# Mamba and MoE block on one core: dt, B and C from one 96-column product, B and C turned by four transpositions

### What does this kernel compute?

```python
dBC = xc @ W_x.T                                   # [16, 512, 64 + 16 + 16]
delta = dBC[..., :64]
Bm = dBC[..., 64:64 + 16]
Cm = dBC[..., 64 + 16:]
delta = softplus(delta @ W_dt.T + b_dt)
deltaA = exp(delta[..., None] * A)
BX = delta[..., None] * Bm[:, :, None, :] * xc[..., None]
hs = scan over time of h = deltaA * h + BX         # [16, 512, 512, 16]
y = einsum('bldn,bln->bld', hs, Cm) + Dp * xc
```

### What does the change do?

The 32 columns of B and C join the stationary operand of `DT_IN`, which now makes 96 rows; one copy brings all 96 rows to `dt_raw`; and one piece (49) turns rows 64 to 95 of `dt_raw` by four transpositions of 32 x 128 into the place where the sixteen matmuls had written. The four `BC_IN` pieces are gone. The copy of a sequence also waits until the transpositions of the one before are done, and the transposing piece waits for that copy.

```diff
-        dt_raw = sb("dt_raw", [DTR, T])
+        dt_raw = sb("dt_raw", [DTR + 2 * NS, T])
...
+        pe_passed = sem("pe_passed")
...
-        BC_IN = (47, 49, 51, 53)
+        BC_IN = 49
...
                     if begun(DC * s):
                         act.wait_ge(dt_done, DC * s)
+                        act.wait_ge(bc_done, s)
                     act.wait_ge(dtr_done, s + 1)
-                    nc.scalar.activation(dt_raw[:, :], side[0:DTR, 0], ACT.Copy).then_inc(dt_raw_ready, 1)
+                    nc.scalar.activation(dt_raw[:, :], side[0:DTR + 2 * NS, 0], ACT.Copy).then_inc(dt_raw_ready, 1)
...
-                    last = mm(side[0:DTR, 0], w_x[:, c, 0:DTR], xc[:, par, c], c == 0, c == DC - 1)
+                    last = mm(side[0:DTR + 2 * NS, 0], w_x[:, c], xc[:, par, c], c == 0, c == DC - 1)
...
-                if q in BC_IN:
-                    j = BC_IN.index(q)
+                if q == BC_IN:
                     if begun(2 * (s - 1)):
                         pe.wait_ge(o_ready, 2 * (s - 1))
-                    elif j == 0:
+                    else:
                         pe.wait_ge(xn_t_ready, MC * (s + 1))
-                    for c in range(DC):
-                        last = mm(side[:, 1, j * 2 * NS:(j + 1) * 2 * NS], xc[:, par, c, j * P:(j + 1) * P],
-                                  w_x[:, c, DTR:DTR + 2 * NS], c == 0, c == DC - 1)
-                    if j == TT - 1:
-                        last.then_inc(bc_done, 1)
+                    pe.wait_ge(dt_raw_ready, s + 1)
+                    pass_waits(pe, pe_passed)
+                    for j in range(TT):
+                        last = nc.tensor.transpose(side[:, 1, j * 2 * NS:(j + 1) * 2 * NS],
+                                                   dt_raw[DTR:DTR + 2 * NS, j * P:(j + 1) * P],
+                                                   ident[DTR:DTR + 2 * NS, DTR:DTR + 2 * NS])
+                    last.then_inc(bc_done, 1)
...
-                    mm(side[:, 0], w_dt[:, c * P:(c + 1) * P], dt_raw[:, :], True, True).then_inc(dt_done, 1)
+                    mm(side[:, 0], w_dt[:, c * P:(c + 1) * P], dt_raw[0:DTR, :], True, True).then_inc(dt_done, 1)
```

### Where does the old version spend its time?

The page is one execution under the profiler, slowest core; times in us unless marked ns, Lnnn a source line. Parts: engine busy times, 40 slices in busy tenths (PEclk is TensorE's granted clock), DMA queues, the critical chain, the costliest instruction groups (busy, mean ns, idle before and its releaser), DMA issues. The chain is left out here.

```text
span 3537.6 us, 56419 instructions
## 1 busy us (share of the span) xinstructions
PE 3001.0 (85%) x17184; PEld 2380.4 (67%) x17184; DVE 2706.8 (77%) x3864; ACT 2034.1 (57%) x3310; POOL 1690.6 (48%) x1813
## 2 busy tenths in 40 slices
PE   6888888787888878778888738999999999999998
PEld 3666666666666666666666626777777777777776
DVE  2989898898988989899898946666666666666665
ACT  5767777676777777777677523433343333333343
POOL 2555465456446546645654513444444444444444
PEclk8999999999999999999999968999999999999999
DMA  1232232223223222322322230000000000000000
GB/s 40 48 72 66 55 72 67 65 50 79 66 49 78 66 55 60 78 67 43 82 50 60 60 112 7 18 19 19 20 19 19 19 20 19 20 19 19 25 13 18
DMA packets 67377, 162.23 MB, mean 46 GB/s; under 512 B 4128, under 2 KB 53536, under 8 KB 54240
## 3 DMA queue, kind: packets, MB, share of 16 engines
q0 software_dynamic: 13824, 100.67, 14.2%
q1 hardware_dynamic: 53216, 57.41, 4.9%
HBM read 40.62 MB, written 16.78 MB: 16 GB/s over the span
## 5 line engine op out<-in xcount | busy, mean ns | idle before, releaser
L603 DVE TENSOR_TENSOR_SCAN stage<-stage,bx_ps 128x512 f32<-128x512 f32 x1024 | 1225.5, 1210 | 220.8 <-PE bx_ps L646 198.1
L328 POOL TENSOR_SCALAR stage<-u_t,bc 128x512 f32<-128x512 f32 x1024 | 716.3, 796 | 533.2 <-PE bx_ps L646 401.7
L646 PE MATMUL ht_ps<-ident,stage 128*128 128x128 f32 x4096 | 642.8, 281 | 208.8 <-DVE stage L603 196.4
L1060 POOL TENSOR_TENSOR stage<-stage 128x512 f32<-128x512 f32 x256 | 330.8, 1292 | 840.5 <-DVE stage L1324 840.5
L462 ACT ACTIVATE stage<-delta,a_neg 128x512 f32<-128x512 f32 x1024 | 701.1, 721 | 27.4 <-DVE stage L603 17.1
L646 PEld LDWEIGHTS bx_ps<-ident,stage 128*128 128x128 f32 x4096 | 503.1, 146 | 307.2 <-issue 259.7
L646 PE MATMUL bx_ps<-ident,stage 128*128 128x128 f32 x4096 | 643.2, 281 | 68.9 <-POOL stage L328 68.9
L646 PEld LDWEIGHTS ht_ps<-ident,stage 128*128 128x128 f32 x4096 | 484.0, 144 | 255.2 <-issue 158.8
L1328 DVE TENSOR_TENSOR f_a_parts<-stage,f_a_parts 128x512 fp32r<-128x512 f32 x256 | 291.1, 1137 | 223.7 <-ACT f_a_parts L1146 223.7
L479 ACT ACTIVATE part<-ht_ps,bc 128x512 f32<-128x512 f32 x384 | 265.0, 690 | 221.6 <-PE ht_ps L646 218.0
L1146 ACT ACTIVATE f_a_parts<-stage 128x512 fp32r<-128x512 f32 x256 | 162.1, 633 | 384.4 <-DVE stage L1324 291.9
(11 more groups left out here) (158 smaller groups left out, 4509.9 us busy)
## 6 DMA issues: line engine op xcount, KB each, us to landing
part_sum<-part POOLq DMA_DIRECT2D x96, 1024.0 KB, 7.0
stage<-x_between SPq DMA_DIRECT2D x32, 512.0 KB, 4.2
xs<-in_x SPq DMA_DIRECT2D x16, 512.0 KB, 4.2
xr<-in_x SPq DMA_DIRECT2D x16, 512.0 KB, 4.1
x_between<-xr SPq DMA_DIRECT2D x16, 512.0 KB, 3.0
out<-stage SPq DMA_DIRECT2D x16, 512.0 KB, 3.2
w_in<-in_w_in SPq DMA_DIRECT2D x1, 1024.0 KB, 6.1
stage<-in_w_gate SPq DMA_DIRECT2D x1, 1024.0 KB, 6.4
```

The costliest lines, as they stand in the source:

```text
L328: nc.gpsimd.tensor_scalar(v[:, n % 2, j], u_t[:, par, j], bc[:, par, j, n:n + 1], 1.0, ALU.mult, ALU.mult).then_inc(v_ready, 1)
L603: nc.vector.tensor_tensor_scan(h[:, n % 2, i], da[:, n % 2, i], bx_ps[i][:, :], 0.0, ALU.mult, ALU.add).then_inc(scan_done, 1)
L646: last = nc.tensor.transpose(out[:, i * P:(i + 1) * P], b, ident[:, :])
L1060: nc.gpsimd.tensor_tensor(aw[:, k], a[:, k], rw_all[:, par, k], ALU.mult).then_inc(aw_step, 1)
```

### How long did it take before?

| what | before |
|---|---|
| time, median of 3 runs | 3532.12 us (3531.96 to 3535.95) |
| the profiled execution: time, span | 3539.38 us, 3537.6 us |
| PE busy | 3001.0 us (85%) |
| DVE busy | 2706.8 us (77%) |
| ACT busy | 2034.1 us (57%) |
| POOL busy | 1690.6 us (48%) |
| the scans on DVE (L603) | 1225.5 us, 1024 of them, mean 1210 ns |
| idle of DVE ahead of the scans | 220.8 us, 198.1 us of it until PE's `bx_ps` |
| `bc` copied by ACT (L411) | 16 times, from 61.0 to 1913.4 us |

### What happened to the run time?

About level: a run takes 0.49% more time than it did.

The changed kernel is slower by half a percent: 3547.59 us, the median of 8 runs (3539.76 to 3562.27), against 3532.04 us (3531.3 to 3537.84, 8 runs) of the kernel before; the ratio is 1.0049, with a 95% interval from 1.0031 to 1.0068. The profiled executions took 3556.96 us and 3539.38 us, each some 7 to 9 us above the median of its kernel. TensorE works less (2986.4 us after 3001.0 us), and VectorE waits more for it. From the page of the changed kernel: the span, the busy times, and the groups of the scans and of the turnings of states, each with busy time, mean ns of one, the idle time before it and what ended that.

What follows compares the result with a forecast made beforehand. The prediction took VectorE to set the pace in the Mamba stretch, so only its idle time (about 2.3 us) and 1 us of the first preparation could be gained; summed as some 2 us, giving 3530 us, range 3525 to 3535 us.

Steps and rivals of the forecast that it cites:

- VectorE can gain only its own idle time of the stretch: Pieces 47 to 55: VectorE, busy 18.65 of 18.80 us, can gain at most 0.15 us, about 2.3 us over 15 sequences.
- the 2.8 us that TensorE saves a sequence: Mamba phase: four B and C pieces free 3.2 us, transpositions add 0.4 us; TensorE saves 45 us in all.
- Slower would need a lower granted clock from a less busy TensorE, which is 1.00 there now: Mamba stretch: the one way named to a slower kernel, with chance 0.07 for slower.
- The product gets more rows and not more columns: dt product and its copy, Mamba phase: more rows but no more columns, so their time was taken as unchanged.
- The transpositions at 0.4 us: Mamba phase: four transpositions with 32 columns moving, put at 0.4 us, bounded by 0.64 us for four with 128.
- Their wait for the copy: Before the transpositions: the new wait holds up nothing, since the dt product one piece earlier waits for the same copy.
- The pause at the end of a sequence: Sequence end: the 4.35 us pause hangs on GpSimd behind the last u, following VectorE's own order, and stays.
- The 1 us of the first preparation: First preparation: a 1.91 us B and C piece ahead of a dt product goes; softplus hides most, 1 us back.
- The terms of the sum, 2.3 and 1 us: Whole kernel: about 2.3 us from VectorE's idle time over 15 sequences and 1 us from the first preparation.

### Why was the prediction wrong?

The prediction was 3530 us, between 3525 and 3535 us, some 2 us less than before; the kernel took 3547.59 us, 15.6 us more.

The main cause: the change takes work from TensorE in a stretch where VectorE sets the pace. It empties piece 47 of each preparation, the place of four small matmuls, and TensorE's wait for VectorE's scan there grows from 0.81 to 2.27 us. Behind that wait its granted clock falls from 1.00 to 0.50 in 8 of the 14 sequences that were compared, and TensorE at 1.2 GHz then holds VectorE up. VectorE waits 25.8 us behind this place where it waited 0.0 us before, of the 32.7 us that the 14 sequences got longer; in the six where the clock stays it waits 0.0 us. With every new instruction kept, and TensorE's waits brought back to 0.88 and 0.65 us by four superfluous matmuls in the empty piece and by issuing the wider product in four parts, VectorE's waits there are 0.2 us. With only the dt product widened to 96 columns in the kernel before, which makes TensorE's pieces shorter, they are 64.6 us and the kernel takes 3637.02 us, 2.9% more.

The Trainium skill's TensorE: Matmul & The Clock Gate says, under What's actually happening, that the gate is set by how busy TensorE has been recently, and under A second HAM failure mode that small pauses between groups of matmuls can make it swing. The granted clock of 1.00 that goes to 0.50 behind 5.00 us with 2.84 us of TensorE work agrees, though in six sequences with the same wait it stays.

- That VectorE can gain only its own idle time of the stretch, 0.15 us a sequence, held as a bound on the gain: the six sequences whose clock stays took 125.0 us each, on average, after 124.6 us in the kernel before, so not even they gained. That taking work from the engine off the path can't lose was the step that failed. I weighed the 2.8 us that TensorE saves a sequence only as time saved, and put at nothing what it costs that TensorE then stands still: 25.8 us of VectorE's waits.
- "Slower would need a lower granted clock from a less busy TensorE, which is 1.00 there now" named the mechanism, and "slower" had a chance of 0.07. The 1.00 was a reading of the kernel as it was, with a wait of 0.81 us. The 0.81 us that the piece had held had to lengthen that very wait, to 1.62 us by these two numbers alone, since it ends with the scan, whatever TensorE does before it; the shorter products made it 2.27 us.
- The product gets more rows and not more columns, so I took its time as unchanged. That was wrong, and the other way than one would fear: from one turning of states to the next, around a product piece, it is 1.74 us with 96 columns and 2.03 us with 64. Over four pieces that is another 1.2 us a sequence that TensorE doesn't need.
- The transpositions at 0.4 us were right: at the full clock they hold the queue for 0.36 us (1172.22 to 1172.58 us). Their wait for the copy held up nothing.
- The pause at the end of a sequence, 4.35 us in the row read, was to stay. It is there (4.75 us in one sequence), but VectorE's waits at that place grew from 70.8 to 77.0 us over the 14 sequences, and the clock is low there for longer in 13 of them, after 8.
- The 1 us of the first preparation came: 0.9 us, of which 0.3 us reached the first scan. The terms of the sum, 2.3 and 1 us, make 3.3 us and not "some 2 us", which changes nothing in the range.
- Nothing was said of the feed-forward phase, which took 13.8 us less. Pauses of TensorE of about 1 us at five turns of its loop, 5.7 us in all, are gone, and the same matmuls keep TensorE busy for 9.4 us less, at a granted clock of 0.95 after 0.94. In the eight traces, those with 169 or 170 packets of instruction transfers all have the pauses, and those with 119 to 123 have none, whatever the Mamba phase does; so, as far as eight traces show, the pauses go with those transfers and not with what is computed. What decides it stays open.

What stays open, too: why the clock falls in some sequences and not in others behind the same wait of 2.27 us. The runs of the changed kernel spread over 22 us (3539.76 to 3562.27), where those of the kernel before beside them spread over 6.5 us. The three longest (3556.96, 3560.35 and 3562.27 us) had a mean granted clock of 0.939, the other five (up to 3547.90 us) one of 0.942 to 0.944. That fits a number of such sequences that differs from run to run, but only one execution was profiled.

### What carries over to other kernels?

Where TensorE works beside a slower engine and hands to it, ask of every removal what its clock does: read the waits around the place, add the freed time to them, and expect that pieces behind a longer wait may run at half speed. Filling the gap can give back waits that cost more than the work saved; here four superfluous matmuls and a product in four parts took VectorE's waits behind them from 25.8 to 0.2 us, though not the whole kernel back to its old time (3546.21 us). When the times of phases that an edit doesn't touch move, take them apart before the edit is judged: here 13.8 us came from the feed-forward phase and hid nearly half of the 31.4 us lost in the other.

### What did the runs show of the hardware?

- With waits of TensorE of 1.24 and 1.42 us in a stretch that is otherwise dense, the granted clock fell to 0.50 behind them in 8 of 14 sequences (the wide product alone); with 0.94 and 0.82 us it fell there in none. The length of a wait doesn't tell by itself: in the kernel before, eight and twelve pieces later, TensorE waits 1.83 and 2.02 us and the granted clock stays at 1.00 (1045.38 to 1055 us).
- What it costs differed with what stands behind: with the old B and C pieces behind it the low clock cost VectorE about 8 us a sequence, with the light transpositions 2.2 to 4.5 us.
- A product with 64 columns between products with 128 holds the queue longer than one with 96 (1.00 us and 0.86 us for 512 moving columns in float32).
- Programs that differ in a few TensorE instructions gained or lost pauses without any releaser, of about 1 us at loop turns in one phase, and in one of them of 3.36 us at the end of some sequences in another.
